# Third stage of a four-layer graph kernel: split products replaced by plain float32 ones, the last eight waves as one product, and a new order on every engine

**Profile.** One profiled execution on the slowest core, in us unless ns is written; L12 is line 12 of the kernel. 1 busy time (PEld: TensorE's weight loads), 2 busy tenths in 40 slices (PEclk: granted clock), 3 DMA queues, 4 the chain that ended last, 5 costly groups with the idle time before them and its releaser, 6 DMA issues.

```text
span 1153.3 us, 20529 instructions
## 1 busy us (share of the span) xinstructions
PE 1094.6 (95%) x6736; PEld 961.6 (83%) x6736; DVE 941.3 (82%) x2940; ACT 908.7 (79%) x1971; POOL 587.4 (51%) x652
## 2 busy tenths in 40 slices
PE   5999999788999999999999999999999999999866
PEld 3888988676888888888888888888888888888755
DVE  6999833257898988999899998989899988899853
ACT  3888855366888888888888888888888888888753
POOL 2333200125665666665556666666666666665531
PEclk9999999798999999999999999999999999999987
DMA  5666579812111111121111222211111111111000
GB/s 155 217 214 216 194 218 296 249 47 65 47 57 56 56 56 57 56 65 57 57 56 57 64 74 68 65 58 57 56 56 57 56 57 56 57 38 38 10 10 18
DMA packets 70267, 99.17 MB, mean 86 GB/s; under 512 B 6673, under 2 KB 28305, under 8 KB 70161
## 3 DMA queue, kind: packets, MB, share of 16 engines
q1 hardware_dynamic: 70160, 97.87, 26.9%
HBM read 63.76 MB, written 34.08 MB: 85 GB/s over the span
## 4 chain that ended last, share of the span: by engine, by line
PE 86%; DVE 5%; ACT 4%; issue 2%; POOL 2%; DMA 2%; POOLq 0%; SPq 0%; DVEq 0%; ACTq 0%
PE bank L444 26%; PE bank L473 14%; PE bank L461 9%; PE bank L463 9%; PE bank L462 9%; PE bank L450 6%; PE bank L492 2%; PE bank L494 2%; PE bank L562 1%; PE bank L567 1%; PE bank L539 1%; PE bank L605 1%; PE bank L544 1%; PE bank L455 1%; PE bank L609 1%
## 5 line engine op out<-in xcount | busy, mean ns | idle before, releaser
L444 PE MATMUL bank<-weights,silu 128*128 128x128 f32 x1024 | 142.4, 284 | 3.0 <-DVE silu L1258 1.5
L444 PEld LDWEIGHTS bank<-weights,silu 128*128 128x128 f32 x1024 | 130.9, 197 | 10.4 <-DVE silu L1258 2.0
L1407 POOL TENSOR_TENSOR perceptron<-perceptron,rms_wide 128x512 f32<-128x512 f32 x32 | 41.3, 1292 | 163.0 <-ACT perceptron L827 163.0
L1451 POOL TENSOR_TENSOR h_lo<-h,h_hi 128x512 fp32r<-128x512 f32 x32 | 41.0, 1280 | 77.5 <-ACT h_hi L855 77.5
L872 ACT ACTIVATE agg_hi<-bank 128x512 fp32r<-128x512 f32 x32 | 19.1, 598 | 64.2 <-PE bank L444 64.2
L1411 POOL TENSOR_TENSOR h_less_n<-h,candidate 128x512 f32<-128x512 f32 x32 | 42.2, 1318 | 49.1 <-ACT candidate L838 49.0
L461 PE MATMUL bank<-h_hi,weights_hi 128*128 128x512 f32 (+1 forms) x128 | 59.3, 463 | 7.9 <-POOL h_lo L1451 7.4
L1425 POOL TENSOR_TENSOR masked<-masked,adj 128x512 f32<-128x512 f32 x32 | 46.9, 1466 | 38.8 <-ACT masked L863 38.8
L473 PE MATMUL bank<-weights,h_col 128*128 128x256 f32 x256 | 62.3, 387 | 2.1 <-ACT h_col L941 2.1
L473 PE MATMUL bank<-weights,h 128*128 128x256 f32 x256 | 62.6, 389 | 1.6 <-ACT h L906 1.6
L473 PE MATMUL bank<-first_weights,h_first 128*128 128x256 f32 x256 | 60.7, 380 | 0.0
(11 more groups left out here) (262 smaller groups left out, 3995.3 us busy)
## 6 DMA issues: line engine op xcount, KB each, us to landing
adj_rows<-in_adj_rows_dram SPq DMA_DIRECT2D x34, 256.0 KB, 3.7
y_dram<-y_out SPq DMA_DIRECT2D x34, 256.0 KB, 3.3
x_first<-in_x_dram SPq DMA_DIRECT2D x32, 256.0 KB, 2.9
h_dram<-h_first SPq DMA_DIRECT2D x32, 256.0 KB, 2.0
message_dram<-told SPq DMA_DIRECT2D x32, 256.0 KB, 2.0
h<-h_dram SPq DMA_DIRECT2D x32, 256.0 KB, 2.8
y_main<-y_dram SPq DMA_DIRECT2D x32, 256.0 KB, 2.7
adj<-in_adj_dram SPq DMA_DIRECT2D x32, 256.0 KB, 2.7
```

What stands on the lines that cost most here:

```text
L444: last = pe.matmul(out[:, b, :], lhs(b), rhs(b), start=start and b == 0, stop=stop, skip_group_check=True)
L1407: pool.tensor_tensor(hidden[3][:, :, :], hidden[3][:, :, :], rms_wide[:, :, :], ALU.mult).then_inc(scaled_3_ready, 1)
```

**Timings so far.**

- median of 3 runs: 1154.0 us (1152.42 to 1155.51)
- the profiled execution: 1155.09 us, span 1153.3 us
- PE, PEld busy: 1094.6 us (95%), 961.6 us (83%)
- DVE, ACT, POOL busy: 941.3 us (82%), 908.7 us (79%), 587.4 us (51%)
- granted TensorE clock, mean: 0.979 of full speed
- chain that ended last: PE 86%, DVE 5%, ACT 4%, issue 2%

**Task.**

```python
h = jnp.maximum(_layernorm(x, axis=-1), 0.0)
x = x + _L0(h, adj)     # convolution + message passing into a GRU
#   x_conv = relu(bn2(conv17(relu(bn1(conv1(h))))) + h)
#   A = exp(-dist(s, s)) * adj, s = h @ w_se.T + b_se;  x_nmp = A @ relu(h @ w_msg.T + b_msg)
#   gi = concat(x_conv, x_nmp) @ w_ih.T + b_ih;  gh = h @ w_hh.T + b_hh;  GRU gates r, z, n
h = jnp.maximum(_layernorm(x, axis=-1), 0.0)
x = x + _L1(h, adj)     # elu(gate * norm * adj @ (h @ theta * norm) + (1 - gate) * h @ W_h)
h = jnp.maximum(_layernorm(x, axis=-1), 0.0)
x = x + _L2(h, adj)     # g = layer_norm(h); g + relu(adj @ g @ W_rel + b_rel + g @ W_root)
h = jnp.maximum(_layernorm(x, axis=-1), 0.0)
x = x + _L3(h, adj)     # agg = eps * h + adj @ h; silu(rmsnorm(agg @ W1 + b1)) @ W2 + b2, W1 128x512
```

**Modification.** Every product of high and low parts in the third stage becomes one plain float32 product (the function `product` in place of `split_product` and `parts_product`). With them go the high and low copies of `h0`, `nmp`, `x_conv` and `agg`, and those of the weights and the gram matrix. For the last eight waves, the 8 x 4 rows of four graphs are stacked on 32 partitions, three times over (high, high and low part), against a block table of 96 rows that holds high, low and high parts, so that one fp32r product of 512 columns does what four float32 products did; the second stage stores these waves in a tensor of their own. The order of pieces on all engines of the third stage is a new one, with other banks, and PE's last piece of a group lies six turns after its entry instead of five.

```diff
-            def parts_product(out, a_hi, a_lo, hi, lo, start, stop):
-                pe.matmul(out, a_hi, hi, start=start, stop=False, skip_group_check=True)
-                pe.matmul(out, a_hi, lo, start=False, stop=False, skip_group_check=True)
-                return pe.matmul(out, a_lo, hi, start=False, stop=stop, skip_group_check=True)
-
-            def split_product(out, name, skip, hi, lo, start=True, stop=True, width=P):
-                part = slice(SPLIT[name] + skip, SPLIT[name] + skip + width)
-                return parts_product(out, weights_hi[:, part], weights_lo[:, part], hi, lo, start, stop)
+            def product(out, name, skip, tile, start=True, stop=True, width=P):
+                part = slice(WIDE[name] + skip, WIDE[name] + skip + width)
+                return pe.matmul(out, weights_wide[:, part], tile, start=start, stop=stop, skip_group_check=True)
...
-                    per_graph(bank[4], lambda b: y_rest[g % 2][:, b, :], lambda b: waves_rest[:, :], start=False).then_inc(conv2_done, 1)
+                    pe.matmul(bank[2][:, :, :], rest_parts[:, :], rest_waves[:, :, :], start=False, stop=True, skip_group_check=True).then_inc(conv2_done, 1)
...
-                    parts_product(bank[2][:, :, :], gram_hi[:, :], gram_lo[:, :], agg_hi[:, :, :], agg_lo[:, :, :], True, True).then_inc(gram_done, 1)
-                    split_product(bank[0][:, :, :], "W1", 0 * P, agg_hi[:, :, :], agg_lo[:, :, :]).then_inc(hidden_done, 1)
+                    pe.matmul(bank[2][:, :, :], gram[:, :], agg[:, :, :], start=True, stop=True).then_inc(gram_done, 1)
+                    product(bank[3][:, :, :], "W1", 0 * P, agg[:, :, :]).then_inc(hidden_done, 1)
...
-            turns(turn3, GROUPS, 5)
+            turns(turn3, GROUPS, 6)
...
-                    act.activation(agg_hi[:, :, :], bank[2][:, :, :], ACT.Copy)
-                    act.activation(agg[:, :, :], bank[2][:, :, :], ACT.Copy).then_inc(agg_ready, 1)
+                    act.activation(agg[:, :, :], bank[1][:, :, :], ACT.Copy).then_inc(agg_ready, 1)
...
-                    act.activation(nmp_hi[:, :, :], bank[4][:, :, :], ACT.Copy).then_inc(nmp_hi_ready, 1)
+                    act.activation(nmp[:, :, :], bank[5][:, :, :], ACT.Copy).then_inc(nmp_ready, 1)
...
-                    dve.tensor_tensor(nmp_lo[:, :, :], bank[4][:, :, :], nmp_hi[:, :, :].bitcast(F32), ALU.subtract).then_inc(nmp_lo_ready, 1)
...
+                    act.activation(rest_parts[:, :], y_rest[g % 2][:, :], ACT.Copy).then_inc(rest_hi_ready, 1)
...
+                    dve.tensor_tensor(rest_parts[2 * REST:, :], y_rest[g % 2][2 * REST:, :], rest_parts[2 * REST:, :].bitcast(F32), ALU.subtract).then_inc(rest_lo_ready, 1)
...
-                    pool.tensor_tensor(h0_lo[g % 2][:, :, :], h0[g % 3][:, :, :], h0_hi[g % 2][:, :, :].bitcast(F32), ALU.subtract).then_inc(h0_lo_ready, 1)
```

More of the change, by code:

```diff
@@ L43 @@
 QUARTER = P // PER
+REST = (LENGTH - P) * PER
 MAGIC = 1.5 * 2.0 ** 23
@@ L391, in turn3 @@
                         sp.wait_ge(rows_summed, STEPS)
+                        for k in range(2): sp.wait_ge(m_stored[k], 16 * len(range(k, GROUPS, 2)))
+                    sp.dma_start(message[g % 3][:, :, :], d_message[:, g.n, :, :]).then_inc(message_loaded[g % 3], 16)
+                    if g.first:
+                        sp.wait_ge(y_done, STEPS)
+                        sp.wait_ge(rows_summed, STEPS)
                     if g.past(4): sp.wait_ge(conv_rel_done, g.steps(2, 2, 4))
+                    if g.past(4): sp.wait_ge(adj_eps_ready, g.upto(4))
                     sp.dma_start(adj[g % 4][:, :, :], d_adj[:, g.n, :, :]).then_inc(adj_loaded[g % 4], 16)
+                g = t.back(7)
+                if g.real:
+                    sp.wait_ge(result_ready, g.upto())
+                    sp.dma_start(d_out[:, g.n, :, :], result[:, :, :]).then_inc(stored, 16)
+                g = t.back(1)
+                if g.real:
+                    if g.first:
+                        sp.wait_ge(y_done, STEPS)
+                        sp.wait_ge(rows_summed, STEPS)
+                        for k in range(3): sp.wait_ge(y_stored[k], 16 * len(range(k, STEPS, 3)))
+                    if g.past(2): sp.wait_ge(inverse_main_done, g.upto(2))
+                    sp.dma_start(y_main[g % 2][:, :, :], d_y[0:P, PER * g.n:PER * (g.n + 1), :]).then_inc(y_loaded[g % 2], 16)
                 g = t.back(2)
@@ L399, in turn3 @@
                     sp.dma_start(x_in[g % 3][:, :, :], d_x[:, g.n, :, :]).then_inc(x_loaded[g % 3], 16)
[L400 to L412, removed]
                 g = t.back(0)
@@ L424, in turn3 @@
                         for k in range(3): sp.wait_ge(y_stored[k], 16 * len(range(k, STEPS, 3)))
[L425 to L432, removed]
+                    if g.past(2): sp.wait_ge(rest_lo_ready, g.upto(2))
+                    for k in range(3):
+                        sp.dma_start(y_rest[g % 2][k * REST:(k + 1) * REST, :], d_rest[PER * g.n:PER * (g.n + 1), :, :].rearrange("g c o -> (g c) o")).then_inc(rest_loaded[g % 2], 16)
+            turns(turn3, GROUPS, 7)
             sp.wait_ge(stored, 16 * GROUPS)
@@ L594, in turn3 @@
             def turn3(t):
+                g = t.back(2)
+                if g.real:
+                    pe.wait_ge(x_conv_ready, g.upto())
+                    product(bank[7][:, :, :], "ih", 0 * P, conv_sum[:, :, :], start=False)
+                g = t.back(3)
+                if g.real:
+                    pe.wait_ge(h1_ready, g.upto())
+                    two_products(bank[6], h1, weight("theta", 2 * P), 0).then_inc(hom_het_done, 1)
+                g = t.back(6)
+                if g.real:
+                    pe.wait_ge(silu_ready, g.steps(4, 4))
+                    per_graph(bank[0], lambda b: silu[1][:, b, :], lambda b: weight("W2", P, 1 * P), start=False, stop=False).then_inc(out_1_done, 1)
+                g = t.back(3)
+                if g.real:
+                    if g.past(2): pe.wait_ge(square_summed, g.upto(2))
+                    two_products(bank[1], h1, weight("theta", 2 * P), 2).then_inc(hom_het_done, 1)
+                    per_graph(bank[2], lambda b: h1[:, b, :], lambda b: weight("W_t")).then_inc(gate_done, 1)
+                    pe.wait_ge(f_hom_steps, g.steps(2, 2))
+                    per_graph(bank[0], lambda b: adj[g % 4][:, b, :], lambda b: f_hom[:, b, :]).then_inc(hom_done, 1)
+                g = t.back(2)
+                if g.real:
+                    pe.wait_ge(nmp_ready, g.upto())
+                    product(bank[7][:, :, :], "ih", 3 * P + 0 * P, nmp[:, :, :], start=False, stop=False).then_inc(gates_done, 1)
                 g = t.back(4)
                 if g.real:
+                    pe.wait_ge(h2nn_ready, g.upto())
+                    turned(bank[6], h2nn).then_inc(h2_turned, 1)
+                g = t.back(2)
+                if g.real:
+                    if g.past(1): pe.wait_ge(gate_summed, g.upto(1))
+                    product(bank[2][:, :, :], "ih", 3 * P + 2 * P, nmp[:, :, :], stop=False)
+                g = t.back(5)
+                if g.real:
+                    pe.wait_ge(rms_scale_ready, g.upto())
+                    spread(bank[3], rms_scale).then_inc(wide_done, 1)
+                g = t.back(4)
+                if g.real:
+                    pe.wait_ge(h2_col_ready, g.upto())
+                    two_products(bank[5], h2_col, weight("rel", 2 * P), 2).then_inc(rel_root_done, 1)
                     two_products(bank[6], h2_col, weight("rel", 2 * P), 0).then_inc(rel_root_done, 1)
@@ L840, in turn3 @@
-                if g.real:
-                    act.wait_ge(hidden_done, g.steps(2, 3))
-                    act.activation(hidden[1][:, :, :], bank[4][:, :, :], ACT.Identity, bias=column("h1")).then_inc(hid_ready, 1)
+                    act.wait_ge(hidden_done, g.steps(3, 4))
+                    act.activation(hidden[2][:, :, :], bank[6][:, :, :], ACT.Identity, bias=column("h2")).then_inc(hid_ready, 1)
                     act.wait_ge(scaled_3_ready, g.upto())
                     act.activation(silu[3][:, :, :], hidden[3][:, :, :], ACT.Tanh, scale=half_rms[:, 3:4]).then_inc(silu_tanh_ready, 1)
-                g = t.back(1)
@@ L856, in turn3 @@
-                g = t.back(5)
-                if g.real:
-                    act.wait_ge(hidden_done, g.steps(3, 3))
-                    act.activation(hidden[2][:, :, :], bank[3][:, :, :], ACT.Identity, bias=column("h2")).then_inc(hid_ready, 1)
                 g = t.back(1)
@@ L870, in turn3 @@
                     last.then_inc(h3_ready, 1)
-                    act.wait_ge(agg_done, g.upto())
-                    act.activation(agg_hi[:, :, :], bank[2][:, :, :], ACT.Copy)
-                    act.activation(agg[:, :, :], bank[2][:, :, :], ACT.Copy).then_inc(agg_ready, 1)
+                g = t.back(5)
+                if g.real:
+                    act.wait_ge(hidden_done, g.steps(4, 4))
```

(166 more changed lines are left out.)

539 lines of the change are left out of this document (208 added, 331 removed).

**Outcome.** The kernel now needs 2.0% more time.

The changed kernel takes 1176.4 us (median of 4 runs, 1173.2 to 1178.5), against 1154.8 us for the kernel before in its 4 runs: a ratio of 1.020, 95% interval 1.018 to 1.022 (the two medians by themselves give 1.019). The forecast was 1217 us, a ratio of 1.055. The direction is right, and the size is off by 41 us.

A forecast was written before the change was run, and what follows sets the result against it. The prediction took TensorE alone to bound the third stage, busy 399.9 of 400 us. It summed 1154 + 59 (32 groups) + 4 (deeper pipeline) = 1217 us, range 1204 to 1236.

The forecast's parts named there:

- 4 us for a deeper pipeline: Ends of the third stage: pipeline up to a turn deeper, partly repaid by shorter paths without copies; estimated 4 us more.
- what leaves the other engines gives nothing back: Third stage: copies leaving VectorE, ScalarE and GpSimd, some 2 us a group on the first two, were hidden behind TensorE.
- The last waves: Third stage, TensorE: eight passes of 0.111 us become one of 0.23 us, minus 0.66 us a group.
- Product term: Third stage, TensorE: 15 products a group each grow by 0.17 us, from 0.70 to 0.865 us, together 2.5 us.
- the new order can't close gaps that are not there: Third stage: TensorE is busy 399.9 of 400 us, so reordering has no gaps to close.
- 32 groups: Third stage: 1.85 us more on TensorE for each of 32 groups, 59 us.

The follow-up runs named there:

- the first four experiments: Kernel before with: last waves as one product, 1146.7 us; plain products, 1218.8 us; both in old order, 1196.3 us; 128 rows for 8, 1141.4 us.

**Why the direction was right and the size wrong.**

A turn is the time from one group's result to the next in the even part of the third stage, which TensorE fills. The forecast was 1.85 us more in each of 32 turns and 4 us for a deeper pipeline, 63 us; in the profiled executions it came to 20.3 us. Of the 43 us between them, the turns hold 17 us and the start and end of the stage 26 us.

**The main cause, foreseen.** The kernel is slower because a plain float32 product of 512 columns holds TensorE longer than the three fp32r passes that it replaces, and TensorE alone sets the pace of the third stage. A plain product is two passes of 0.43 us in the trace, 0.86 us; a split one is three of 0.23 us, 0.70 us. With nothing changed but these 15 products of a group (and the copies that they needed), the kernel took 1218.8 us against 1151.7 us: 5.7% slower, 67 us. The Trainium skill (FP8 and Floating Point Precision, TensorE Precision Notes) says that true FP32 goes through the array in four passes; the trace shows two records for a product and 0.86 us, 3.7 times the 0.23 us of an fp32r pass, which comes near to it.

**That what leaves the other engines gives nothing back** held in the even turns. VectorE fell from 360 to 322 us of 400, ScalarE from 348 to 315 (1.6 and 1.2 us a turn, where the forecast said some 2 us), and TensorE was busy in 399.9 us before and 400.0 us after. The plain products alone made a turn 2.30 us longer and not 2.5 us. With the lengths above the sum is 15 x 0.16 = 2.4 us; the other 0.1 us stays open.

**The last waves were mis-sized.** The step "the last waves shrink from eight passes of 0.111 us to one of 0.23 us, minus 0.66 us" took the pass time of products with 128 rows for products with 8. With plain products and the old order the one product saved 0.98 us a turn (29.62 to 28.64 us), and 1.04 us in the new order (29.62 to 28.58 us), where a wait of 0.06 us for h3 (the normed input of the last layer, made by ScalarE) is gone. That is the 0.66 us of the forecast and 0.38 us for the price of the 8 rows: with four products of 128 rows put in their place, passes and columns the same, the kernel before went from 27.32 to 26.94 us a turn. The evidence lay in the trace of the kernel before: from start to start the 8-row products took 1.09 us and their neighbours 0.98 and 0.99 us, against 0.89 us.

**The steady turn.** Product term forecast 2.5, measured 2.30 us; last waves forecast -0.66, measured -0.98 us; order forecast 0, measured -0.06 us. Together 1.26 us in place of 1.85 us. Over the 26 even turns this is 31.5 us (two of before were 0.67 us longer than the rest, with a wait for the low part of `agg`) in place of 48 us. So the forecast's "the new order can't close gaps that are not there" was right to within 0.06 us a turn.

**"32 groups" and "4 us for a deeper pipeline" were the larger miss.** The step that failed is that the growth of a turn was charged for all 32 groups, and 4 us added on top. At the start and at the end of the stage TensorE waits for other engines (in the kernel before, 51.6 of the 60 us from 240 to 300 us were busy, against 399.9 of 400 us later), so there the shorter paths, the order and the clock count too. The plain products alone, 2.30 us a turn, made the start 5.9 us longer and the end 2.4 us shorter, together 3.5 us and not 6 x 2.30 = 14 us. I had 6 x 1.85 + 4 = 15 us for this part; it came out at -11.2 us (7.2 at the start, 4.0 at the end). With plain products, the one product and the old order (ScalarE's copy of the wave rows, which the one product needs, placed behind h3) it was -2.3 us; the remaining 9 us came with the new order, nearly all ahead of the first result, and the clock has a part in them. The pipeline is a turn deeper, and still TensorE's first product of the stage and the first result lie 105.8 us apart before (219.10 to 324.86 us) and 100.3 us after (217.35 to 317.65 us): the count of turns did not set this time.

What the start looks like, in windows, with the granted clock in the third column from the right, in the kernel before:

```profile
217.00:222.00 5.00, 2.90 (x11) 2.53 (x11) 0.00 (x0) 1.81 (x3) 1.26 (x1) 0.50 0.94 298
222.00:227.00 5.00, 3.77 (x16) 3.28 (x16) 0.00 (x0) 2.55 (x5) 0.58 (x1) 0.50 0.83 279
227.00:232.00 5.00, 5.00 (x18) 3.88 (x16) 1.15 (x2) 2.33 (x4) 1.92 (x2) 0.50 0.05 14
240.00:300.00 60.00, 51.62 (x296) 42.99 (x297) 44.80 (x140) 38.79 (x81) 31.48 (x35) 0.94 0.17 54
212.00:325.00 113.00, 96.10 (x538) 81.24 (x539) 72.88 (x217) 72.82 (x148) 52.48 (x57) 0.89 0.24 77
```

in the one with plain products and the one product in the old order, the copy of the wave rows behind h3:

```profile
217.00:222.00 5.00, 3.36 (x10) 2.12 (x10) 0.28 (x1) 2.64 (x5) 0.00 (x0) 0.66 0.86 259
...
240.00:300.00 60.00, 52.04 (x237) 34.99 (x237) 38.25 (x129) 34.47 (x74) 26.52 (x31) 0.91 0.14 44
212.00:325.00 113.00, 97.33 (x440) 64.26 (x440) 68.10 (x207) 66.91 (x137) 45.34 (x50) 0.92 0.26 80
```

and in the changed kernel:

```profile
217.00:222.00 5.00, 3.56 (x4) 0.92 (x4) 0.28 (x1) 3.02 (x6) 0.00 (x0) 0.66 0.83 250
222.00:227.00 5.00, 4.58 (x26) 3.20 (x27) 1.91 (x2) 2.10 (x4) 1.50 (x2) 1.00 0.97 330
227.00:232.00 5.00, 5.00 (x16) 2.40 (x16) 1.38 (x2) 3.16 (x6) 0.00 (x0) 1.00 0.37 130
240.00:300.00 60.00, 54.27 (x256) 36.77 (x257) 44.38 (x137) 39.32 (x84) 26.97 (x31) 0.97 0.13 41
212.00:325.00 113.00, 100.55 (x482) 66.79 (x480) 74.21 (x222) 72.15 (x150) 48.48 (x53) 0.97 0.26 83
```

The kernel before went through the 15 us from 217 to 232 us at the lower clock of 1.2 GHz (0.50), after TensorE had been idle for 7.4 us until the low part of `h0` was there; the changed one was back at 2.4 GHz from 222 us on, after 4.8 us of idleness, and from 240 to 300 us its TensorE was busy for 54.3 us against 51.6 and 52.0 us. How long the lower clock lasts is not fixed by the idleness ahead of it: the kernel with only the last waves changed and the copy behind h3 was idle for 7.3 us at the same place, and then at the lower clock for 6.8 us there and not 17 us.

The executions on record say how much of this is the clock. Of the 12 executions of the kernel before that were timed beside the first four experiments, the four with a mean granted clock of 0.985 took 1150.1 to 1150.9 us, and the two with 0.979 took 1155.4 and 1155.8 us. The difference of 0.006 is some 14 us more at the lower clock, for some 5 us of time: as an estimate, a microsecond at the lower clock goes with 0.4 us of time.

From 212 to 325 us the profiled executions above spent some 25, 18 and 7 us at the lower clock (0.89, 0.92 and 0.97 of 113 us). So of the 7.2 us by which the changed kernel has its first result earlier than the one before, most goes with the clock, and of the 8.1 us between the two orders some 4 us, both estimates. Whole executions with the same mean clock of 0.991 took 1182.4 us in the old order and 1175.3 us in the new one: some 7 us are the order's without a difference of clock. Whether the new order also brings the higher clock or the profiled execution had it by chance stays open; the four executions of the changed kernel lie at 0.987 to 0.992, the four of the old order at 0.983 to 0.991.

**The account by runs.** Taken in this order, one on top of the other, the plain products are +5.7%, the last waves as one product -2.9% and the new order -0.85%: the ratio of 1.020 that was measured. In another order the shares differ: the last waves as one product, put into the kernel before, gave only -0.5% (1146.7 against 1151.7 us), and -0.75% with ScalarE's copy of the wave rows moved behind h3.

**What to carry to other kernels.**

Compare precisions on TensorE by the time from one start to the next at the very shape, records counted per call: here two float32 passes (0.86 us) lose to three fp32r passes (0.70 us) at 512 columns. Price a group of instructions that is to be replaced by the starts around it as well, since a small product can slow its neighbours. And multiply a difference per turn only by the turns that the bounding engine fills; the start and end of a pipeline need a sum of their own, best from the starts of the first and last results.

**What the hardware showed beyond that.**

Four float32 products of 8 rows and 128 columns cost 0.38 us more than four of 128 rows (a turn of 27.32 against 26.94 us), partly on the products ahead of and behind them. The Trainium skill (TensorE: Matmul & The Clock Gate, Why this matters for your kernels) says that a single product with 32 rows takes the time of one with 128; no run here had 32 rows, and at 8 the measurement shows a price. The 96-row fp32r product had none that could be seen: 0.23 us in the chain of the changed kernel.

The one product for the last waves was worth 0.98 us a turn beside plain products and only 0.32 us beside split ones (27.32 to 27.00 us), where VectorE was busy for 374 of 400 us and TensorE's weight loads waited for VectorE's low part of `agg` and ScalarE's h3. The same edit had two prices, and which one holds depends on how close the other engines are behind TensorE.
